# Moving the small arithmetic of every norm to GpSimd, and the row addition behind the first normalisation

**Profile.** The page is one execution under the profiler, slowest core; times in us unless marked ns, Lnnn a source line. Parts: engine busy times, 40 slices in busy tenths (PEclk is TensorE's granted clock), DMA queues, the critical chain, the costliest instruction groups (busy, mean ns, idle before and its releaser), DMA issues.

```text
span 2629.8 us, 42733 instructions
## 1 busy us (share of the span) xinstructions
PE 2302.6 (88%) x11585; PEld 1499.8 (57%) x11585; DVE 1578.0 (60%) x5494; ACT 1425.8 (54%) x5145; POOL 1046.3 (40%) x1124
## 2 busy tenths in 40 slices
PE   5799999999899898989898989798888878697887
PEld 2365655656556564747465655556655546566664
DVE  4456477676665766666576767676645646364541
ACT  1263646658464554737474747464655646465632
POOL 0223241232233433333334343433555545487665
PEclk9899999999899999989899999998999999798989
DMA  4302020100302011111203030302353243353323
GB/s 161 99 11 64 14 62 1 51 9 1 94 9 70 17 53 35 46 49 30 48 17 94 1 95 0 86 16 81 103 126 97 78 121 90 112 163 98 92 62 105
DMA packets 203923, 168.32 MB, mean 64 GB/s; under 512 B 56847, under 2 KB 196717, under 8 KB 203452
## 3 DMA queue, kind: packets, MB, share of 16 engines
q1 hardware_dynamic: 189372, 140.73, 18.6%
q0 software_dynamic: 14336, 25.28, 3.3%
HBM read 125.11 MB, written 53.40 MB: 68 GB/s over the span
## 4 chain that ended last, share of the span: by engine, by line
PE 37%; issue 24%; DVE 16%; POOL 12%; ACT 5%; SPq 3%; DMA 2%; POOLq 0%; DVEq 0%; another core or an unknown queue 0%; ACTq 0%
PE p L970 7%; PE p L950 4%; PE p L873 4%; PE p L933 3%; PE p L909 3%; POOL l_scratch L1719 3%; PE p L867 3%; PE p L884 2%; PE pg L942 2%; PE p L923 2%; DVE l_xnat L1450 2%; POOL l_kbd L1712 2%; POOL l_xres L1665 2%; DVE ln_stats L1348 1%; PE p L1023 1%
## 5 line engine op out<-in xcount | busy, mean ns | idle before, releaser
L1161 ACT ACTIVATE l_scratch<-p,l_mx 128x64 f32<-128x64 f32 x2048 | 483.4, 323 | 30.8 <-DVE l_mx L1395 20.2
L950 PE MATMUL p<-warm 128*128 128x512 bf16 x1802 | 476.1, 394 | 1.2 <-DVE l_sums L1343 1.2
L1712 POOL TENSOR_TENSOR l_kbd<-l_kg,headmask 128x512 f32<-128x512 f32 x256 | 264.1, 1044 | 385.0 <-PE p L909 289.6
L942 PEld LDWEIGHTS pg<-slots,wcat 128*128 128x128 f32 x1024 | 174.7, 197 | 287.6 <-DVE slots L1649 218.6
L1697 POOL TENSOR_TENSOR ln_rstd<-ln_ve,neghalf 128x4 f32<-128x4 f32 x96 | 98.2, 1022 | 547.2 <-DVE ln_ve L1357 545.1
L942 PE MATMUL pg<-slots,wcat 128*128 128x16 f32 x1024 | 180.9, 252 | 125.7 <-DVE slots L1649 105.0
L933 PEld LDWEIGHTS p<-l_vg,l_scratch 128*128 128x128 f32 x2048 | 254.4, 193 | 62.3 <-ACT l_scratch L1169 37.7
L950 PEld LDWEIGHTS p<-warm 128*128 128x128 bf16 x1802 | 185.4, 107 | 173.5 <-issue 40.0
L933 PE MATMUL p<-l_vg,l_scratch 128*128 128x34 f32 x2048 | 264.0, 276 | 6.8 <-ACT l_scratch L1169 4.5
L909 PE MATMUL p<-l_kbd,l_qT 128*128 128x512 f32 x512 | 265.4, 600 | 0.6 <-POOL l_kbd L1712 0.5
L1719 POOL TENSOR_TENSOR l_scratch<-l_scratch,gp 128x512 f32<-128x512 f32 x128 | 162.5, 1270 | 221.3 <-DVE l_sums L1400 219.8
(11 more groups left out here) (281 smaller groups left out, 4381.7 us busy)
## 6 DMA issues: line engine op xcount, KB each, us to landing
xln<-xln_dram SPq DMA_DIRECT2D x40, 512.0 KB, 4.7
l_vg<-v_dram SPq DMA_DIRECT2D x32, 544.0 KB
x_dram<-l_xres SPq DMA_DIRECT2D x32, 512.0 KB, 4.2
l_kg<-k_dram SPq DMA_DIRECT2D x32, 256.0 KB
xln_dram<-l_xnat SPq DMA_DIRECT2D x16, 512.0 KB, 3.0
l_xres<-x_dram SPq DMA_DIRECT2D x16, 512.0 KB
x_dram<-l_xnat SPq DMA_DIRECT2D x16, 512.0 KB
xin<-in_x SPq DMA_DIRECT2D x12, 512.0 KB, 3.8
```

Source lines behind the costliest of these rows:

```text
L942: pe.matmul(pg[:, 0:B], wcat[:, :], slots[:, s % STEPS, :], start=True, stop=True).then_inc(l_pe, 1)
L950: pe.matmul(banks[1][0] if layer > NC_ else px, warm[:, 0:P], warm[:, :], start=True, stop=True)
L1161: i = act.activation(w.ex[b % 2][:, NE * j + h, :], banks[lane][j][:, h * SK:(h + 1) * SK], ACT.Exp, scale=-1.0, bias=w.mx[:, u % 4, h:h + 1])
L1712: pool.tensor_tensor(w.kbd[b % 2][:, j, :, :], w.kg[:, j, b:b + 1, :].broadcast_to([P, NE, SK]), headmask[:, :].rearrange("p (a o) -> p a ...
```

**Starting point.**

| what | value |
|---|---|
| time, median of 3 runs | 2620.91 us (2616.39 to 2623.07) |
| the profiled execution's own time | 2631.95 us |
| its span | 2629.8 us |
| busy: TensorE, VectorE, ScalarE, GpSimd | 88%, 60%, 54%, 40% |
| chain that ended last, by engine | PE 37%, issue 24%, DVE 16%, POOL 12%, ACT 5% |
| of it DVE `l_xnat` L1450 | 2% |
| GpSimd power, 128x4 (L1697), x96 | 1022 ns mean |
| GpSimd row addition of the scan block (L1665, `rowOut`), x16 | 2374 ns mean |
| TensorE dummy products (L950), x1802 | 476.1 us |

**Task.**

```python
def _layernorm(x, axis=-1, eps=1e-05):
    m = jnp.mean(x, axis=axis, keepdims=True)
    v = jnp.var(x, axis=axis, keepdims=True)
    return (x - m) / jnp.sqrt(v + eps)

# inside the scan block (x is the normalised input)
residual = x
norm = jnp.sqrt(jnp.mean(x * x, axis=-1, keepdims=True) + EPS)
xn = x * (norm_w / norm)
...
return y + residual

# the whole
x = x + scan_block(_layernorm(x));    x = x + cross_attention0(_layernorm(x), ctx)
x = x + low_rank_ffn(_layernorm(x));  x = x + lstm_position_attention(_layernorm(x))
x = x + cross_attention1(_layernorm(x), ctx);  x = x + experts(_layernorm(x))
```

**Modification.** All operations between the statistics and the normalisation are issued by GpSimd, one after the other: adding epsilon, the power, the product with the mean and its sign; for norm 0 also the second norm's epsilon, power and product, and the scale and bias of the residual base. The VectorE steps `rms` and `offset` are gone, and so is VectorE's epsilon. The normalisations wait for GpSimd's counter directly. The residual base waits for the end of the whole chain of norm 0 (before: for two VectorE operations between its two powers). The row addition `brow` also waits for VectorE's normalisation of norm 0. The planner is given 1.75 us and 4.2 us for the two new GpSimd steps.

```diff
 def norm_steps(k, after, rms=False):
-    steps = [("dve", "stat", 2 * k + h, 1.2, after[h:h + 1]) for h in range(2)]
-    steps += [("pool", "root", k, 1.0, [("stat", 2 * k + 1)])]
-    if rms:
-        steps += [("dve", "rms", 0, 1.2, [("root", k)]), ("pool", "root", 9, 1.0, [("rms", 0)])]
-    steps += [("dve", "offset", k, 0.35 if rms else 0.2, [("root", 9 if rms else k)])]
-    steps += [("act", "norm", 2 * k, 1.2, [("offset", k)]), ("dve", "norm", 2 * k + 1, 1.0, [("offset", k)])]
+    steps = [("dve", "stat", 2 * k + h, 1.15, after[h:h + 1]) for h in range(2)]
+    steps += [("pool", "rms" if rms else "root", k, 4.2 if rms else 1.75, [("stat", 2 * k + 1)])]
+    ready = ("rms" if rms else "root", k)
+    steps += [("act", "norm", 2 * k, 1.2, [ready]), ("dve", "norm", 2 * k + 1, 1.0, [ready])]
...
-    steps += [("act", "base", 0, 2.4, [("rms", 0)]), ("pool", "brow", 0, 2.3, [("base", 0)]),
+    steps += [("act", "base", 0, 2.4, [("rms", 0)]), ("pool", "brow", 0, 2.3, [("base", 0), ("norm", 1)]),
...
 # ScalarE: norm, then base
-                    act.wait_ge(s.offset, s.before(layer, n, k) + 1)
+                    act.wait_ge(s.inv, s.before_roots(layer, n, k) + (4 if k else 8))
...
-                        act.wait_ge(s.small, s.before_small(0, n, 0) + 10)
+                        act.wait_ge(s.inv, s.before_roots(0, n, 0) + 10)
...
 # VectorE: end of statistics(), and rms() and offset(), which go
-                if h:
-                    dve.wait_ge(s.small, small + 4)
-                    dve.tensor_scalar(s.ve[:, 0, :], s.mv[:, :, 1], EPS, None, ALU.add).then_inc(s.small, 1)
-            def rms(s, small, roots):
...
-            def offset(s, scale):
-                dve.scalar_tensor_tensor(s.shift[:, :], s.mv[:, :, 0], -1.0, scale, ALU.mult, ALU.mult).then_inc(s.offset, 1)
...
 # GpSimd: norms 1 to 5
+                        pool.tensor_tensor(s.ve[:, 0, :], s.mv[:, :, 1], eps4[:, :], ALU.add).then_inc(s.inv, 1)
+                        pool.wait_ge(s.inv, done + 1)
                         pool.tensor_tensor(s.rstd[:, 0, :], s.ve[:, 0, :], neghalf[:, :], ALU.pow).then_inc(s.inv, 1)
+                        pool.wait_ge(s.inv, done + 2)
+                        pool.tensor_tensor(s.tmp[:, 1, :], s.mv[:, :, 0], s.rstd[:, 0, :], ALU.mult).then_inc(s.inv, 1)
+                        pool.wait_ge(s.inv, done + 3)
+                        pool.tensor_tensor(s.shift[:, :], s.tmp[:, 1, :], minus4[:, :], ALU.mult).then_inc(s.inv, 1)
 # GpSimd: norm 0
+                elif family == "rms":
+                    done = s.before_roots(0, n, 0)
+                    pool.wait_ge(s.small, s.before_small(0, n, 0) + 4)
+                    if positive(n):
+                        pool.wait_ge(s.normed_act, s.before(0, n, 0))
+                        pool.wait_ge(s.normed_dve, s.before(0, n, 0))
+                        pool.wait_ge(l0.base_ready, n)
+                    pool.tensor_tensor(s.ve[:, 0, :], s.mv[:, :, 1], eps4[:, :], ALU.add).then_inc(s.inv, 1)
+                    pool.wait_ge(s.inv, done + 1)
+                    pool.tensor_tensor(s.rstd[:, 0, :], s.ve[:, 0, :], neghalf[:, :], ALU.pow).then_inc(s.inv, 1)
+                    pool.wait_ge(s.inv, done + 2)
+                    pool.tensor_tensor(s.tmp[:, 0, :], s.rstd[:, 0, :], s.rstd[:, 0, :], ALU.mult).then_inc(s.inv, 1)
+                    pool.wait_ge(s.inv, done + 3)
+                    pool.tensor_tensor(s.tmp[:, 1, :], s.tmp[:, 0, :], s.mv[:, :, 1], ALU.mult).then_inc(s.inv, 1)
+                    pool.wait_ge(s.inv, done + 4)
+                    pool.tensor_tensor(s.ve[:, 1, :], s.tmp[:, 1, :], eps4[:, :], ALU.add)
+                    pool.tensor_tensor(s.tmp[:, 3, :], s.mv[:, :, 0], minus4[:, :], ALU.mult).then_inc(s.inv, 1)
+                    pool.wait_ge(s.inv, done + 5)
+                    pool.tensor_tensor(s.rstd[:, 1, :], s.ve[:, 1, :], neghalf[:, :], ALU.pow).then_inc(s.inv, 1)
+                    pool.wait_ge(s.inv, done + 6)
+                    pool.tensor_tensor(s.tmp[:, 4, :], s.rstd[:, 0, :], s.rstd[:, 1, :], ALU.mult).then_inc(s.inv, 1)
+                    pool.wait_ge(s.inv, done + 7)
+                    pool.tensor_tensor(s.shift[:, :], s.tmp[:, 3, :], s.tmp[:, 4, :], ALU.mult).then_inc(s.inv, 1)
+                    pool.tensor_tensor(s.tmp[:, 2, :], s.tmp[:, 3, :], s.rstd[:, 0, :], ALU.mult).then_inc(s.inv, 1)
+                    pool.tensor_tensor(s.tmp[:, 0, :], s.rstd[:, 0, :], minus4[:, :], ALU.subtract).then_inc(s.inv, 1)
                 elif family == "brow":
                     pool.wait_ge(l0.base_ready, n + 1)
+                    pool.wait_ge(s.normed_dve, s.before(0, n, 0) + 1)
                     add_row(lane, rowOut, l0.f_base)
```

More of the change, by code:

```diff
@@ L101, in __init__ @@
         self.ve, self.rstd = sb(f"{name}_ve", [P, 2, GB]), sb(f"{name}_rstd", [P, 2, GB])
-        self.tmp = sb(f"{name}_tmp", [P, 4, GB])
+        self.tmp, self.spare = sb(f"{name}_tmp", [P, 5, GB]), sb(f"{name}_spare", [P, 2])
         self.shift = sb(f"{name}_shift", [P, GB])
-        self.offset = sem(f"{name}_offset")
         self.small, self.inv = sem(f"{name}_small"), sem(f"{name}_inv")
@@ L113, in before_small @@
     def before_small(self, layer, n, k):
-        return 26 * n + (0, 11, 16, 21)[k] if layer == 0 else 26 * self.first + 10 * n + 5 * (k - 4)
+        return 4 * self.before(layer, n, k)
     def before_roots(self, layer, n, k):
-        return 5 * n + (0, 2, 3, 4)[k] if layer == 0 else 5 * self.first + 3 * n + k - 4
+        return 22 * n + (0, 10, 14, 18)[k] if layer == 0 else 22 * self.first + 9 * n + 4 * (k - 4)
 class Scan:
@@ L522, in decoder_program @@
         neghalf = sb("neghalf", [P, GB])
+        eps4, minus4 = sb("eps4", [P, GB]), sb("minus4", [P, GB])
         ones_row = sb("ones_row", [1, NE])
@@ L1123, in act_step @@
                         act.wait_ge(s.turned, 2 * s.before(0, n, 0))
-                    src, scale = (w.xres, s.rstd[:, 0, :]) if k else (xin[lane], s.tmp[:, 1, :])
+                    src, scale = (w.xres, s.rstd[:, 0, :]) if k else (xin[lane], s.tmp[:, 4, :])
                     for b in (0, 1):
@@ L1259, in _ @@
             dve.memset(neghalf[:, :], -0.5)
+            dve.memset(eps4[:, :], EPS)
+            dve.memset(minus4[:, :], -1.0)
             dve.memset(ones_row[:, :], 1.0)
@@ L1350, in statistics @@
                 dve.wait_ge(s.small, small + 2 * h + 1)
-                dve.memset(s.tmp[:, 0, h:h + 1], 0.0)
+                dve.memset(s.spare[:, h:h + 1], 0.0)
                 for b in (2 * h, 2 * h + 1):
@@ L1439, in dve_step @@
                         statistics(s, h, small, w.xres)
-                elif family == "rms":
-                    rms(s, s.before_small(0, n, 0), s.before_roots(0, n, 0))
                 elif family == "norm":
                     k, h = divmod(i_, 2)
-                    dve.wait_ge(s.offset, s.before(layer, n, k) + 1)
+                    dve.wait_ge(s.inv, s.before_roots(layer, n, k) + (4 if k else 8))
                     if k == 0 and positive(n):
@@ L1451, in dve_step @@
                     i.then_inc(s.normed_dve, 1)
[L1452 to L1460, removed]
                 elif family == "carryin":
@@ L1688, in pool_step @@
                         pool.tensor_tensor(po[lane].nrm[:, 1, :], po[lane].nrm[:, 0, :], neghalf[:, :], ALU.pow).then_inc(po[lane].root, 1)
-                    elif i_ == 9:
-                        pool.wait_ge(s.small, s.before_small(0, n, 0) + 8)
-                        pool.tensor_tensor(s.rstd[:, 1, :], s.ve[:, 1, :], neghalf[:, :], ALU.pow).then_inc(s.inv, 1)
-                    else:
[L1693 to L1696, removed]
+                    else:
+                        done = s.before_roots(layer, n, i_)
+                        pool.wait_ge(s.small, s.before_small(layer, n, i_) + 4)
+                        pool.tensor_tensor(s.ve[:, 0, :], s.mv[:, :, 1], eps4[:, :], ALU.add).then_inc(s.inv, 1)
+                        pool.wait_ge(s.inv, done + 1)
```

**Outcome.** New time over old: 0.9894, so faster.

| what | before | after |
|---|---|---|
| median of 8 runs | 2621.99 us (2606.43 to 2635.25) | 2594.47 us (2581.70 to 2606.09) |
| ratio, 95% interval | | 0.9894 [0.9857, 0.9930] |
| the profiled execution's own time | 2631.95 us | 2589.33 us |
| first norm of the first of the eight bodies (start of its second power) | 701.90 us | 707.67 us |
| the same in the last of the eight | 1697.05 us | 1655.73 us |

The change is faster by 27.5 us, 1.1%. The seven steps from body to body between the first and the last of the eight took 995.2 us before and 948.1 after: 47 us, 6.7 us a body. The mean granted TensorE clock in this stretch was 0.941 of full speed before and 0.963 after; how much of the 47 us goes with the clock is not shown.

What follows compares the result with a forecast made beforehand. Dependency chains crossing engines were taken as the bound. Eight bodies times (3.8 + 2.6) us gave 51 us, counted half as 26 us, nothing from the four earlier bodies: likeliest 2595 us, range 2565 to 2625.

Steps and rivals of the forecast that it cites:

- The bound: Mid-span: dependency chains crossing engines bind the kernel, not one engine; in eight bodies the chain passes through the first norm.
- The size of the pair's stretch: First norm's two VectorE normalisations, eight bodies: letting GpSimd's row addition follow cuts each from 2.31 to 0.41 us, 3.8 us together.
- Row addition and small chain as two separate gains: First norm, eight bodies: 3.8 us from the later row addition plus 2.6 us from small operations after the first power.
- small chain: Small operations after the first norm's first power: 5.6 us before, estimated 3.0 us on GpSimd, so 2.6 us won.
- Half of the sum counted: Eight bodies: 26 of 51 us counted, as the other lane, the recurrence and TensorE's work take over the chain.
- Nothing elsewhere: Other norms about even, perhaps 0.1 us worse; the four earlier bodies, where TensorE is nearly full, give nothing.
- The way to slower: GpSimd's longer in-order queue adds 0.4 us to some 80 later norms, no gain elsewhere: about 2645 us; slower 0.16.

**Why the total came out as forecast, and which steps did not.**

The main cause of the measured gain is one pair of instructions. In each of the eight bodies that run layer 0 beside layer 1, VectorE's two normalisations of the first norm stood for 5.72 us beside unbroken GpSimd work; undisturbed they take 0.73 us. With nothing changed in the kernel before but a wait that holds GpSimd's row addition back until VectorE's normalisation is done, every order kept, the time fell from 2615.26 to 2572.25 us, ratio 0.9836. The whole change reaches 0.9894: its seven steps between these bodies are as short (948.1 us, with the wait alone 951.9, before 995.2), and it gives part of the gain back in a new order behind them. That the total, 2594.47 us, fell on the forecast of 2595 is luck: two errors of the forecast cancelled.

- **The bound.** The forecast said that the kernel is bound by chains across engines and that the chain passes through this pair. Right: of the chain that ended last, the pair's line made up 4.1% of the stretch of the eight bodies, some 41 us, and was gone from the chain's leading lines with the wait alone. The busy share of TensorE hardly moved (88% to 89%).
- **The size of the pair's stretch.** Forecast 3.8 us a body off the pair; measured 5.72 to 2.03 us, 3.7. The agreement is luck too. The forecast took both normalisations as 2.31 us long and the row addition as the whole cause. Only the first normalisation waited for it (2.3 us). The second waited 3.48 us, for a copy and three products that GpSimd issued behind it without a gap, so 5.0 us were there to be won. In the changed kernel a mask or other products stand beside the pair and 2.03 us are left; it takes 0.73 only where GpSimd is made to stand still.
- **Row addition and small chain as two separate gains.** This step failed. They were added up, 3.8 us a body for letting the row addition follow and 2.6 for the shorter chain. With the small chain alone on GpSimd and no new wait for the row addition, the pair was as short (1.46 to 2.60 us) and the ratio 0.9881, beside 0.9894 and 0.9891 with both parts: the longer wait of the residual base already moves the row addition behind the pair. The chain on GpSimd took 2.6 to 2.9 us from the end of the first power to the bias (3.0 forecast). But the 5.6 us that it was held against leave out the wait for VectorE ahead of its first operation; from the first power's end it took 5.4 to 13.4 us before. What the shorter chain is worth by itself stays open.
- **Half of the sum counted.** This step failed too. The forecast took 26 of 51 us because other work would take over as the chain. The traces show 47 us less over the seven steps between the eight bodies after the change, 43 with the wait alone, so more than half came through (the granted clock, 0.941 before and 0.955 to 0.963 in these two, may have a part in it). A likely reason is that in VectorE's in-order queue the recurrence's next operation stood directly behind the pair, 0.03 us after it in each of the eight bodies.
- **Nothing elsewhere.** The third step that failed, the other way. With the new order the first of the eight bodies reached its first norm 6 us later (707.67 against 701.90). Behind the twelve bodies that hold layer 0 the new order costs more: with the changed kernel's operations and the old order throughout the ratio was 0.9803 [0.9782, 0.9823]; with the new order only behind the twelve bodies 0.9893 [0.9865, 0.9920]. So a gain that was counted by half met a loss that was not counted.
- **The way to slower.** The forecast feared that longer GpSimd work would put 0.4 us on each of some 80 later norms, and gave 2645 us for it; 80 times 0.4 is 32 us, which makes 2653 from 2621. The same GpSimd work in the old order made the kernel 2% faster. What cost time was the order that the planner drew from the new steps and durations, and not the operations.

The Trainium skill, page "SBUF — State Buffer", section "SBUF: two separate sides", says that GpSimd shares one pair of ports with VectorE, when VectorE is in a 2-port mode or has two SBUF inputs (the latter only against a GpSimd operation that reads SBUF); the pair is an exclusive lock, whichever starts first has it for the whole instruction, and the other is blocked. The trace agrees that the two normalisations stood blocked (5.71 us beside GpSimd work, 0.73 without); in which mode they ran it does not show. It differs in one place, and there the measurement decides: beside a GpSimd power that had started 0.25 us earlier and ran for 1.02 us, a pair of normalisations of the same shape was not blocked and took 0.73 us. VectorE, then GpSimd, in the kernel before:

```profile
101.72 0.73 DVE L1450 TENSOR_SCALAR l_xnat<-xln,ln_mv,ln_tmp 128x256 f32<-128x256 f32 x2
```

```profile
101.47 1.02 POOL L1697 TENSOR_TENSOR ln_rstd<-ln_ve,neghalf 128x4 f32<-128x4 f32 x1 [0.28 <-DVE ln_ve L1357]
```

**What to carry to other kernels.**

When one VectorE instruction has lengths far apart in one trace (here 410 and 2314 ns), lay GpSimd's timeline beside it and look for unbroken work: here a gap of 0.97 us in GpSimd's queue at the right place was worth more than moving the small operations. Try that as a single wait with every order kept, before moving work between engines; it told the cause from the rest here. Where a planner makes the order, a change of its steps draws a new order for stages that the change does not concern, and that has a price of its own (about 0.9% here), which is to be measured by running the new operations in the old order.

**What the runs showed of the hardware.**

- A VectorE instruction that waits for GpSimd can stay blocked through several GpSimd instructions that follow one another without a gap: 3.48 us through a copy and three 1.0 us products in each of the eight bodies, where 0.4 us is its own length. It does not always: in the changed kernel at 1400.87 us the second normalisation took 1.13 us and ended 0.15 us behind the first of three such products. What decides between the two is not shown.
- It goes the other way too. In the changed kernel one power of 128x4 on GpSimd took 3.04 us beside VectorE's 2.31 us scan, where the median is 1.02 us. The first line is VectorE's, the others GpSimd's:

```profile
737.55 2.31 DVE L1453 TENSOR_TENSOR_SCAN l_scratch<-l_scratch 128x1032 f32<-128x1032 f32 x1
```

```profile
737.65 3.04 POOL L1663 TENSOR_TENSOR ln_rstd<-ln_ve,neghalf 128x4 f32<-128x4 f32 x1
740.77 0.61 POOL L1665 TENSOR_TENSOR ln_tmp<-ln_mv,ln_rstd 128x4 f32<-128x4 f32 x1
```

- On GpSimd an addition or a product of 128x4 takes 0.20 us, about as long as the 1x1 form (0.185 us); a power of the same shape takes five times that, 1.02 us.
- Runs of the changed kernel spread by 24 us (2581.70 to 2606.09), and the mean granted TensorE clock goes with them, from 0.954 to 0.943 of full speed; that is about as much as the change itself gains (27.5 us).
